# Both cross attentions as a pipeline over the batches, with scores in row groups, and the router's logits turned in the mixer

**Profiler page.** How to read it: one execution, slowest core, us unless ns; L and a number is a source line. 1 busy time by engine, 2 the same in 40 slices (tenths; PEclk the granted TensorE clock), 3 DMA queues, 4 the chain that set the end, 5 groups by cost and what they waited for, 6 DMA issues and landing times. The chain is left out here.

```text
span 2127.5 us, 36400 instructions
## 1 busy us (share of the span) xinstructions
PE 1641.2 (77%) x13334; PEld 1213.3 (57%) x13334; DVE 961.5 (45%) x2400; ACT 636.7 (30%) x1599; POOL 412.5 (19%) x477
## 2 busy tenths in 40 slices
PE   5999999948888599969832658895476546999985
PEld 3667777735555478734312634564254435999984
DVE  3566766723343355567535225534445341222216
ACT  2444444412222165624300114320133301333320
POOL 2445555510000100031200000201000035111112
PEclk9999999979999699979965879876689756999997
DMA  6761111111110400033512330000111164555533
GB/s 209 245 198 44 42 42 44 41 37 34 42 41 31 144 1 1 2 76 95 130 36 50 86 88 11 1 1 0 52 54 56 39 236 133 189 176 183 188 114 115
DMA packets 156728, 175.87 MB, mean 83 GB/s; under 512 B 62104, under 2 KB 128960, under 8 KB 155296
## 3 DMA queue, kind: packets, MB, share of 16 engines
q1 hardware_dynamic: 153168, 164.45, 26.1%
q0 software_dynamic: 3408, 9.38, 1.2%
HBM read 99.07 MB, written 41.16 MB: 66 GB/s over the span
## 5 line engine op out<-in xcount | busy, mean ns | idle before, releaser
L3094 ACT ACTIVATE eb_hidden<-PS,eb_tile_bias 128x128 f32<-128x128 f32 x312 | 89.2, 368 | 225.4 <-PE PS L3333 225.4
L3333 PEld LDWEIGHTS PS<-eb_xt,eb_up 128*128 128x128 f32 x1248 | 153.7, 194 | 4.8 <-DVE eb_xt L3197 0.9
L3333 PE MATMUL PS<-eb_xt,eb_up 128*128 128x128 f32 x1248 | 154.3, 277 | 0.5 <-DVE eb_xt L3197 0.5
L3344 PE MATMUL PS<-eb_down,eb_hidden 128*128 x624 | 147.4, 379 | 0.0
L604 PE MATMUL PS<-XT,sa_wqk 128*128 128x256 f32 x512 | 130.3, 399 | 14.5 <-DMA sa_wqk<-in_sa_wqk 14.5
L455 ACT ACTIVATE sa_probs<-PS,sa_neg_max 128x128 f32<-128x128 f32 (+1 forms) x256 | 104.1, 422 | 71.7 <-DVE sa_neg_max L515 71.2
L3344 PEld LDWEIGHTS PS<-eb_down,eb_hidden 128*128 128x128 f32 x624 | 112.6, 190 | 12.1
L604 PEld LDWEIGHTS PS<-XT,sa_wqk 128*128 128x128 f32 x512 | 94.2, 194 | 36.9 <-DMA sa_wqk<-in_sa_wqk 12.7
L399 POOL TENSOR_TENSOR sa_swapped<-sa_swapped,sa_sin 128x512 f32<-128x512 f32 x64 | 88.2, 1378 | 129.1 <-DMA sa_swapped<-sa_raw 129.1
L3221 DVE TENSOR_SCALAR eb_yrow<-PS,eb_row_weight 128x256 f32<-128x256 f32 x39 | 18.9, 484 | 208.7 <-PE PS L3344 208.7
L3059 POOL DMA_INDIRECT eb_pairs<-eb_yrow,eb_row_to_i x39 | 37.5, 962 | 242.9 <-DVE eb_yrow L3221 242.9
(11 more groups left out here) (458 smaller groups left out, 3611.0 us busy)
## 6 DMA issues: line engine op xcount, KB each, us to landing
eb_up<-in_eb_up SPq DMA_DIRECT2D x39, 1024.0 KB, 5.7
eb_rows_in<-empty_rows SPq DMA_DIRECT2D x18, 1040.0 KB, 7.2
sa_swapped<-sa_raw SPq DMA_DIRECT2D x256, 64.0 KB, 2.0
mp_shifted<-mixer_v_t SPq DMA_DIRECT2D x32, 256.0 KB, 6.3
eb_down<-in_eb_down SPq DMA_DIRECT2D x8, 1024.0 KB, 15.1
eb_xrow<-eb_rows_in SPq DMA_DIRECT2D x39, 130.0 KB, 4.6
eb_pair<-eb_pairs SPq DMA_DIRECT2D x8, 512.0 KB, 4.2
ea_up<-in_ea_up SPq DMA_DIRECT2D x8, 384.0 KB, 7.4
```

What stands on the lines that cost most here:

```text
L3094: nc.scalar.activation(hidden[:, h % 2, m, :], half_banks(h)[:, m, :], ACT.Relu, bias=tile_bias[:, h // 2, n:n + 1])
L3333: last = mm(half_banks(h)[:, m, :], up[:, j % UB, c, (h % 2) * (HB // 2) + m, :], xt[:, j % 2, c, :], start=c == 0, stop=c == KC - 1)
L3344: last = mm(PS[:, 4 + j % 2, a * D:(a + 1) * D], hidden[:, h % 2, m, a * P:(a + 1) * P], down[:, bass.ds(e, 1), (h % 2) * (HB // 2) + m, : ...
```

**Timings so far.**

- time, median of 3 runs: 2128.44 us (2122.87 to 2132.65)
- profiled execution, its own time: 2129.23 us
- its span in the profile: 2127.5 us
- mean granted clock of TensorE: 0.881
- TensorE (PE) busy: 1641.2 us, 77%
- VectorE (DVE) busy: 961.5 us, 45%
- ScalarE (ACT) busy: 636.7 us, 30%
- first to last score matmul of the float32 stage: 486.0 to 686.1 us
- first to last score matmul of the bf16 stage: 1518.9 to 1682.5 us

**Task.**

```python
Q = (query @ Wq.T + bq).reshape(B, SQ, H, Dh).transpose(0, 2, 1, 3)      # H = 16, Dh = 16
K = (key_value @ Wk.T + bk).reshape(B, SKV, H, Dh).transpose(0, 2, 1, 3)
V = (key_value @ Wv.T + bv).reshape(B, SKV, H, Dh).transpose(0, 2, 1, 3)
scores = jnp.einsum('bhqd,bhkd->bhqk', Q, K) / scale
weights = jax.nn.softmax(scores, axis=-1)
attn = jnp.einsum('bhqk,bhkd->bhqd', weights, V)
attn = attn.transpose(0, 2, 1, 3).reshape(B, SQ, H * Dh)
return attn @ Wo.T + bo
```

```python
h1 = jax.nn.silu(router_feat @ r_w1 + r_b1)
logits = (h1 @ r_w2 + r_b2).reshape(B, L, H, 4)
```

**Modification.** In both cross attentions the batches run as a software pipeline in twelve iterations (i from -2 to 9), unrolled. Iteration i holds the projections of batch i + 2, the maxima of batch i + 1, the scores and exponents of batch i, the outputs of batch i - 1 and the norm of batch i - 2. The exponents of both halves of a batch stand early in the iteration, the second half ahead of the projections. The keys hold 4 heads per chunk of 128 rows rather than 8: score matmuls take 32 rows each, in four row groups, and those for the maxima 64 rows, in two. Scores use banks 0 to 3, maxima banks 4 and 5, and all else turns through banks 6 and 7. Exponents are taken a bank at a time. In the float32 stage ScalarE takes the queries with scale and bias, and GpSimd adds the output's bias to x ahead of time. Residual and new x are read and written in place, without DMA. The context and masks are loaded once. In the mixer, the router's logits come out as 32 rows for each of four token tiles, in four column groups of one bank, and are turned after.

The diff, cut to its core (removed code that the listing above shows is mostly left out):

```diff
-    UNITS, HU = 4, 4
+    UNITS = TB * KC
+    QD, VD = 3, 4
...
+        k = sb("k", [P, QD, KC, HU, CTX], PD)
...
+        def units(i):
+            u = [("pv", 2 * (i - 1) + x) for x in range(2)] if valid(i - 1) else []
+            u += [("q", i + 2), ("kv", i + 2)] if valid(i + 2) else []
+            u += [("tq", 2 * (i - 1) + t) for t in range(TB)] if valid(i - 1) else []
+            u += [("x", i - 2)] if valid(i - 2) else []
+            u += [("ot", i - 1)] if valid(i - 1) else []
+            u += [("mt", i + 1)] if valid(i + 1) else []
+            return u + ([("out", i - 1)] if valid(i - 1) else [])
+
+        ITERATIONS = range(-2, B + 2)
+        order = [unit for i in ITERATIONS for unit in units(i)]
+        bank_of = {unit: 6 + n % 2 for n, unit in enumerate(order)}
+        previous = {unit: order[n - 2] if n >= 2 else None for n, unit in enumerate(order)}
+        released_by = {"q": q_taken, "kv": kv_taken, "pv": raw_ready, "tq": o_ready, "mt": maxt_ready, "ot": ot_ready,
...
-                load(0)
-                load(1)
-                with sp.Fori(0, B - 2) as b:
-                    norm.load(sp, b)
-                    load(b + 2)
-                    norm.store(sp, b)
-                for b in range(B - 2, B):
-                    norm.load(sp, b)
-                    norm.store(sp, b)
...
+                def prepare(b):
+                    if half:
+                        if b >= 2:
+                            pool.wait_ge(q_done, b - 1)
+                        nc.gpsimd.tensor_copy(xt16[:, b % 2, :, :], core.xt_of(b)).then_inc(x_cast, 1)
+                    else:
+                        nc.gpsimd.tensor_tensor(core.x_of(b), core.x_of(b),
+                                                bo[:, :].unsqueeze(1).to_broadcast([P, TB, D]), ALU.add)\
+                            .then_inc(bias_added, 1)
...
+                def take_q(b):
+                    act.wait_ge(q_done, b + 1)
+                    from_q = bank("q", b).rearrange("p (c n) -> p c n", c=KC)
+                    if half:
+                        if b:
+                            act.wait_ge(q_ready, KC * b)
+                        nc.scalar.activation(q_round[:], from_q, ACT.Copy).then_inc(q_taken, 1)
+                        return
+                    if b >= QD:
+                        act.wait_ge(s_done, 8 * (b - QD + 1))
+                    for c in range(KC):
+                        nc.scalar.activation(q[:, b % QD, c, :], from_q[:, c, :], ACT.Identity, scale=DH ** -0.5,
+                                             bias=bq_scaled[:, c:c + 1]).then_inc(q_ready, 1)
+                    act.wait_ge(q_ready, KC * (b + 1))
...
+                def exponentials(b, c):
+                    if b >= 2:
+                        act.wait_ge(pv_done, 2 * (b - 1))
+                    for r in range(4):
+                        act.wait_ge(s_done, 8 * b + 4 * c + r + 1)
+                        h = HC * c + 2 * r
+                        nc.scalar.activation(probs[0:CTX, b % 2, h:h + 2, :],
+                                             PS[0:CTX, r, :].rearrange("p (h n) -> p h n", n=SEQ), ACT.Exp)\
+                            .then_inc(exp_ready, 1)
...
+                for i in ITERATIONS:
+                    if half and valid(i - 2):
+                        round_out(i - 2)
+                    if valid(i):
+                        exponentials(i, 0)
+                    if valid(i - 1):
+                        take_raw(2 * (i - 1))
+                        take_raw(2 * (i - 1) + 1)
+                    if valid(i):
+                        exponentials(i, 1)
+                    if valid(i + 2):
+                        take_q(i + 2)
+                        if half:
+                            round_kv(i + 2)
+                    if valid(i - 2):
+                        take_xt(i - 2)
+                    if valid(i - 1):
+                        take_ot(i - 1)
+                    if valid(i + 1):
+                        take_max_rows(i + 1)
...
+                    k_from = k_round[:] if half else k_bank(b)
+                    for c in range(KC):
+                        nc.vector.scalar_tensor_tensor(k[:, b % QD, c, :, :],
+                                                       k_from[:, c, :].unsqueeze(1).to_broadcast([P, HU, CTX]),
+                                                       bk[:, c:c + 1], spread(head_mask[:], CTX), ALU.add, ALU.mult)\
...
+                def mask_keys(b):
+                    nc.vector.tensor_scalar(mask_kq[:, b, :], causal_kq[:], keymask_col[:, b:b + 1], None, ALU.add)\
+                        .then_inc(masks_done, 1)
...
+                for i in ITERATIONS:
+                    if half and valid(i + 1):
+                        mask_keys(i + 1)
+                    if valid(i - 2):
+                        add_residual(i - 2)
+                    if valid(i + 1):
+                        maximum(i + 1, 0)
+                        maximum(i + 1, 1)
+                    if half and valid(i + 2):
+                        finish_q(i + 2)
+                    if valid(i + 2):
+                        take_kv(i + 2)
+                    if valid(i + 1):
+                        maximum(i + 1, 2)
+                    if valid(i - 2):
+                        new_x(i - 2)
+                    if valid(i + 1):
+                        maximum(i + 1, 3)
+                        split_maxima(i + 1)
+                    if valid(i - 1):
+                        normalize(i - 1)
...
+                def scores_for_max(b, u):
+                    t, c = u // KC, u % KC
+                    pe.wait_ge(q_ready, KC * (b + 1))
+                    pe.wait_ge(k_ready, KC * (b + 1))
+                    if UNITS * b + u:
+                        pe.wait_ge(m_used, UNITS * b + u)
+                    if half:
+                        pe.wait_ge(masks_done, 2)
+                        for a in range(2):
+                            mm(PS[:, 4 + a, 0:HU * CTX], core.ident16[:],
+                               mask_qk[:, t, b, :].unsqueeze(1).to_broadcast([P, HU, CTX]), start=True, stop=False,
+                               skip_group_check=True)
-                        h = HC * c + HU * a
-                        last = mm(PS[:, bank + a, 0:HU * CTX], q[:, c, t * P:(t + 1) * P], k[:, h:h + HU, :],
...
-                        last = mm(PS[:, bank + a, 0:HU * CTX], q[:, c, t * P:(t + 1) * P], k[:, h:h + HU, :],
-                                  start=True, stop=not half, skip_group_check=True)
+                        rows = slice(64 * a, 64 * a + 64)
+                        last = mm(PS[:, 4 + a, 0:HU * CTX], q[rows, b % QD, c, t * P:(t + 1) * P],
+                                  k[rows, b % QD, c, :, :], start=not half, stop=True, skip_group_check=True)
+                    last.then_inc(m_done, 1)
...
+                def scores(b, c):
+                    def to(r, i):
+                        return PS[0:CTX, r, i * SEQ:(i + 1) * SEQ]
+
+                    for i in range(2):
+                        for r in range(4):
+                            if i == 0 and 8 * b + 4 * c >= 4:
+                                pe.wait_ge(exp_ready, 8 * b + 4 * c + r - 3)
+                            rows = slice(32 * r, 32 * r + 32)
+                            mm(to(r, i), k[rows, b % QD, c, 2 * (r % 2) + i, :], q[rows, b % QD, c, :], start=i == 0,
+                               stop=False, skip_group_check=True)
+                    pe.wait_ge(maxt_ready, b + 1)
+                        pe.wait_ge(masks_done, 2 + b + 1)
+                    for r in range(4):
+                        for i in range(2):
+                            last = mm(to(r, i), sel[:, HC * c + 2 * r + i, :], max_t[:, b % 2, :], start=False,
+                                      stop=not half, skip_group_check=True)
+                        if half:
+                            last = mm(PS[0:CTX, r, :].rearrange("p (h n) -> p h n", n=SEQ), core.ident16[:, 0:CTX],
+                                      mask_kq[:, b, :].unsqueeze(1).to_broadcast([P, 2, SEQ]), start=False, stop=True,
+                                      skip_group_check=True)
+                        last.then_inc(s_done, 1)
...
+                def outputs(n):
+                    b, x = n // 2, n % 2
+                    bank_free(("pv", n))
+                    pe.wait_ge(exp_ready, 8 * b + 4 * x + 4)
+                    pe.wait_ge(v_ready, b + 1)
+                    for u in range(2):
...
+                for i in ITERATIONS:
+                    if valid(i + 1):
+                        scores_for_max(i + 1, 0)
+                    if valid(i):
+                        scores(i, 0)
+                    if valid(i + 1):
+                        scores_for_max(i + 1, 1)
+                    if valid(i - 1):
+                        outputs(2 * (i - 1))
+                        outputs(2 * (i - 1) + 1)
+                    if valid(i):
```

(198 more changed lines are left out.)

492 lines of the change are left out of this document (189 added, 303 removed).

**Estimate beforehand.** The prediction took TensorE to bound both cross attention stages. Minus 68 us (float32 stage), minus 42 (bf16 stage) and minus 14 (mixer) sum to minus 124, or 2005 us, between 1965 and 2040.

**Effect.** The kernel now needs 3.6% less time.

| | before | changed kernel |
|---|---|---|
| median | 2130.55 us (2122.87 to 2133.99, 4 runs) | 2052.07 us (2048.84 to 2055.01, 4 runs) |
| ratio | | 0.9636, 95% interval 0.9605 to 0.9668 |
| profiled execution, its span | 2129.23, 2127.5 us | 2055.01, 2053.3 us |
| mean granted clock | 0.881 | 0.865 |

What follows compares the result with a forecast made beforehand.

Steps and rivals of the forecast that it cites:

- about 17 us: Float32 cross attention: an iteration, bound by TensorE with one turn of outputs through VectorE and ScalarE exposed, takes about 17 us.
- 16.5 us counterpart: Bf16 cross attention: a batch takes about 16.5 us for near 23.
- batches of 26.5 and 23 us before: Kernel before: a batch costs near 26.5 us in the float32 stage and near 23 us in the bf16 stage.
- 7 us a batch off the scores: Float32 score matmuls in four row groups: 2 us a batch for 8.95, 7 less.
- 2.5 were forecast: Float32 matmuls for the maxima, in two row groups: half of their 4.95 us a batch, 2.5 less.
- 9.5: Float32 stage: scores and maxima together take 9.5 us a batch off TensorE.
- 3.5 off: Bf16 score matmuls, 4.6 us a batch before: row groups give some 3.5 us a batch.
- 2 us of waits off a batch: Bf16 stage: waits give 2 us of a batch's saving.
- 68 and 42: Whole stages: float32 minus 68 us, bf16 minus 42 us, with longer fill and drain already counted.
- the score banks shared by both halves and ScalarE's chain of exponents and copies: Strongest way to no gain: this chain holds an iteration at 26 us, giving 2145 us; slower by over 0.5% had 0.03.
- The fill: Twelve iterations fill and drain more: some 8 us in the float32 stage, 10 in the bf16 stage.
- The mixer: Router: 120 matmuls covering 23.4 us lose about two thirds four abreast, a turn and a copy come in: minus 14 us.

**Why the prediction was right in its direction and wrong in its size.**

The forecast was 2005 us (1965 to 2040), 124 us less; measured were 2052 us, 78 us less (ratio 0.9636, interval 0.9605 to 0.9668).

**The main cause.** Of the 78 us the router gave 20, and nearly all of the other 58 comes from multiplying 32 and 64 rows instead of 128 in the matmuls of the scores and maxima. With full rows put back in the new pipeline the kernel took 2110.7 us (0.9900 of before), 56 us more than the changed kernel; the router, put back alone, cost 20 us (2074.3 us, 0.9730). Each of the two figures is uncertain by some 8 us. Together they account for the whole gain, so the pipeline in the order in which it was built gains nothing that can be measured: with full rows its float32 stage took 267.2 us against 241.2 before, and its bf16 stage 195.4 against 203.6. By these two stages alone the pipeline cost 18 us and the row groups gave 66; the rest of the program scatters by some us from trace to trace, so the whole kernel's 2 and 56 are no sharper. What kept it from paying is the tail of each iteration. With two edits of order, TensorE's second half of scores behind the projections and VectorE's third maximum and new x ahead of the keys, the kernel took 1981 us (0.9280). The row groups were taken out of the new pipeline only; what they would bring in the old loop wasn't run. Nor were the smaller parts of the change (x and residual in place, the bias on GpSimd, the context loaded once) run alone.

**The step that failed** is the iteration of "about 17 us" of the float32 stage, "bound by TensorE", and its 16.5 us counterpart of the bf16 stage. Measured were 21.9 and 19.3. They were reckoned from batches of 26.5 and 23 us before; measured from copy to copy of the turned maxima those took 27.4 and 22.4. The steps that led to 17:

- *Sizes read from groups.* The forecast took 7 us a batch off the scores, from groups that cover 71.6 us before and would cover about 16 after. But the score matmuls alternate with the selector's, and the busy time of a group also counts what overlaps the other group. Followed in time, half a batch of scores and selector took 4.3 us before (eight turns of 0.54) and 2.0 after: 4.7 us a batch less. The maxima went from 1.14 to 0.72 us a set, 1.7 a batch less where 2.5 were forecast. So TensorE's saving was 6.4 us a batch by the starts, not 9.5. By TensorE's busy time it was 7.7 (from 23.1 us a batch before to 15.4 with both edits of order, both at a clock of 0.99); the 1.3 us between the two figures aren't explained, and either falls short of 9.5. In the bf16 stage the same misreading was larger: a score matmul there held TensorE for 0.11 us, sixteen of them 1.8 us a batch, and the forecast took 3.5 off; going back to full rows made a bf16 batch only 0.8 us longer (20.2 for 19.3).
- *Idle time.* TensorE was idle 4.2 us of a float32 batch before, and 4.1 after (29.9 of 161 us over 7.3 batches). The pipeline removed the old waits and put in new ones: 2.4 us on a maximum that stands behind the keys in VectorE's order, up to 1.6 us on the normalisation, 0.8 on the turned outputs. Moving the maximum and the new x ahead of the keys, alone, brought 29 us (2023.8 us, 0.9500). In the bf16 stage the forecast took 2 us of waits off a batch; idle time fell from 6.4 to 4.9 us, and the waits on the maxima there were up to 3.2 us long.
- *The clock.* The forecast took every duration at the clock of the kernel before. Between the first and the last score of the float32 stage the granted clock fell from 0.99 to 0.88; behind the hole in the tail four matmuls took 1.40 us instead of 0.79. It isn't the narrow matmuls: with full rows it was 0.86, and the kernel with both edits of order has them and 0.99. It isn't the wait on the maxima alone: with 17 of its 19 us gone it was 0.88 still, though the wait for the normalisation had grown from 6.8 to 10.8 us. With the second half of the scores in the tail it was 0.95, and with both edits 0.99. TensorE's busy time was then 15.4 us a batch against 17.9 in the changed kernel for the same work, so about 2.5 us a batch went to the half clock, about as much as the 2.3 us by which idle time was longer. In the bf16 stage the clock was 0.87 before and 0.81 in the changed kernel. The Trainium skill describes a kernel that waits for a DMA in every tile and so starts each next one at the lower rate (TensorE: Matmul & The Clock Gate, section HAM oscillation — how this bites in real kernels). The waits there are longer than the 2.4 us in the tail here, and the trace agrees in part: among the kernels of the new pipeline the clock was 0.88 with the holes in the tail and 0.99 with most of them filled, but the kernel before waited up to 2.0 us in every batch and had 0.99.

So 17 us was within reach of this pipeline: with both edits of order a batch took 17.1 and 15.3 us, and the two stages 70.0 and 47.3 us less than before, where 68 and 42 were forecast. But that agreement with the float32 forecast is luck in its terms: TensorE's work shrank by less than 9.5 us, and idle time, off which the forecast took nothing in this stage, by 2.5. The forecast named as what could stop the gain the score banks shared by both halves and ScalarE's chain of exponents and copies, with an iteration at 26 us and 2145 us in all; neither stopped it. Nor does 2145 follow from the forecast's own terms: with the float32 batch at 26 us, 18 us more of fill and 14 less in the mixer they give 2128 us, and with the bf16 batch at 26 us too, 2152. No wait of TensorE for an exponent is among those of the float32 stage; VectorE's order held it.

**The fill** was near: from the first projection to the first scores the float32 stage took 15.5 us before and 23.4 after, 7.9 us more. Drain, from the last scores to the next stage, took 1.8 us more, so 9.7 in all where 8 were forecast; in the bf16 stage it was 7.6 where 10 were.

**The mixer** was undersized. The forecast read its 14 us from 120 router matmuls in a stretch that held only three of the four turns. All 160 covered 31.3 us before and cover 6.7 after, and TensorE's wait ahead of them fell from 13.5 to 8.4 us. The kernel with the old router says 20 us, with some 8 of uncertainty; in its trace the time from the mixer's first projection to the bf16 stage was 20.9 us longer than in the changed kernel and still 6.2 shorter than before. No edit explains those 6.2 us, but they are no more than the scatter of this stretch: in the six kernels with the new router, whose mixer is the same, it took from 554.1 to 561.1 us. This error was to the good and hid a part of the other.

**What to carry to other kernels.**

Take the saving of a matmul group from the starts of the groups around it in order of time, not from its busy time, when it alternates with another group. When a software pipeline is laid out, write down for each engine what stands ahead of the piece that another one waits for: one reduction and the new x behind a late input cost 29 us here. Keep independent matmuls for the end of the iteration, where small dependent pieces follow one another, since here the holes there went with a lower clock, and so cost twice.

**What the runs showed of the hardware.**

Sixteen float32 matmul instructions of 32 rows in four row groups took 1.03 us, from their start to that of the next group, where sixteen of 128 rows took 3.46, a factor of 3.4; four of 64 rows in two groups took 0.72 where four of 128 rows took 1.14, a factor of 1.6. The Trainium skill reports 3.07 for four tiles of 32 rows at 512 columns (TensorE: Matmul & The Clock Gate, section Why this matters for your kernels); this trace has a little more, at 256 columns.

The granted clock of the float32 stage can't be told from how much TensorE idles in all: the kernel before idled 31 of 201 us there and had 0.99, the one with VectorE's order changed idled 21 of 151 us and had 0.88. What in the tail of the iteration makes the difference, these runs don't settle; they show only that 0.95 and 0.99 came back when the second half of the scores was put there. That edit fills a wait and also puts matmuls between the turns (transposes) that otherwise follow one another in the tail, and no run parts the two.
